# Leaving out TensorE's identity products in the steady rounds of a four-block transformer kernel

## The diff under test

The table of the identities for every sequence is emptied. The four products ahead of the second unit of maxima in ATTN0 (32 sequences) and the three ahead of the token shift in LOCAL0 (30 sequences) are gone, and with them TensorE's early wait for the one bank that they wrote. The table of both ends stays as it is.

```diff
-STEADY_FILLERS = {(ATTN0, "maxes", 1): (4, 3), (LOCAL0, "shift", 0): (3, 0)}
+STEADY_FILLERS = {}
 END_FILLERS = {
     (0, ATTN0): {("mix", 0): 7, ("mix", 1): 6},
     (1, ATTN0): {("maxes", 2): 5, ("mix", 0): 4},
...
```

## The computation

```python
x = x + attn0(layernorm(x))      # 16 heads of 8, softmax over all 256 keys
x = x + ffn0(layernorm(x))       # 128 -> 512, relu -> 128
x = x + attn1(layernorm(x))      # 16 heads of 8, rotary, causal, output projection
x = x + local_block(layernorm(x))
# local_block: two layers, each
#   h = shift_token(x); q, k, v = split(h @ wqkv)      # 8 heads of 64
#   q, k = rotary(l2norm(q) * qs), rotary(l2norm(k) * ks)
#   x = x + windowed_attention(q, k, v) @ wo           # windows of 64 and the one before
#   a, g = split((layernorm(shift_token(x)) * lg + lb) @ w1 + b1)
#   x = x + (a * gelu(g)) @ w2 + b2
```

## Baseline

| | before |
|---|---|
| median of 3 runs | 2946.95 us |
| the profiled execution: its own time / its span | 2951.99 us / 2950.3 us |
| busy: PE / DVE / ACT / POOL, share of the span | 90% / 78% / 72% / 53% |
| chain that ended last: PE / ACT / DVE / POOL | 50% / 28% / 11% / 4% |
| granted TensorE clock, mean of the execution | 0.976 |
| granted clock in each 200 us from 400 to 2600 us | 0.99 or 1.00 |
| granted clock, 100 to 200 us / 2800 to 2950 us | 0.81 / 0.89 |
| identity products (line 1030) in the execution | 340 |
| identity products of the steady table | 32 x 4 + 30 x 3 = 218 |

### Profiler output for the unedited kernel

The page is one execution under the profiler, slowest core; times in us unless marked ns, Lnnn a source line. Parts: engine busy times, 40 slices in busy tenths (PEclk is TensorE's granted clock), DMA queues, the critical chain, the costliest instruction groups (busy, mean ns, idle before and its releaser), DMA issues.

```text
span 2950.3 us, 68787 instructions
## 1 busy us (share of the span) xinstructions
PE 2662.8 (90%) x24276; PEld 1920.5 (65%) x24276; DVE 2306.6 (78%) x5760; ACT 2127.6 (72%) x5956; POOL 1577.1 (53%) x1749
## 2 busy tenths in 40 slices
PE   4678999999999999999999999999999999999887
PEld 2455666666666676666666666666676666666665
DVE  3457888888888888888888888888888888887763
ACT  2356787777777777777777777777777877777763
POOL 1034565565556556555655655555565555556652
PEclk7789999999999999999999999999999999999997
DMA  2000000000000000000000000000000000000000
GB/s 81 3 3 4 5 5 4 7 7 6 7 7 5 4 7 7 6 7 7 5 4 7 7 6 7 7 5 4 7 7 6 7 7 5 6 5 7 5 5 6
DMA packets 41985, 22.65 MB, mean 8 GB/s; under 512 B 21130, under 2 KB 40884, under 8 KB 41652
## 3 DMA queue, kind: packets, MB, share of 16 engines
q1 hardware_dynamic: 41652, 18.24, 2.2%
HBM read 9.86 MB, written 4.19 MB: 5 GB/s over the span
## 4 chain that ended last, share of the span: by engine, by line
PE 50%; ACT 28%; DVE 11%; POOL 4%; issue 3%; DMA 0%; POOLq 0%; SPq 0%; DVEq 0%; ACTq 0%
PE bank L1177 7%; ACT probs L756 7%; ACT P L788 6%; PE bank L1074 5%; PE bank L1257 5%; PE bank L1140 4%; DVE negmax L896 4%; PE bank L1188 4%; ACT rawP L788 3%; PE bank L1249 3%; PE bank L1118 2%; PE bank L1095 2%; PE bank L1162 2%; PE bank L1214 2%; PE bank L1208 2%
## 5 line engine op out<-in xcount | busy, mean ns | idle before, releaser
L756 ACT ACTIVATE probs<-bank 128x512 f32<-128x512 f32 (+1 forms) x1024 | 478.2, 566 | 200.5 <-PE bank L1118 199.5
L896 DVE TENSOR_REDUCE negmax<-bank 128x2 f32<-128x512 f32 (+1 forms) x896 | 549.8, 679 | 37.9 <-PE bank L1095 37.7
L1177 PE MATMUL bank<-wqkv_sb,hS 128*128 128x512 f32 x768 | 417.7, 629 | 51.1 <-ACT hS L725 28.5
L688 POOL TENSOR_TENSOR rn<-ss_kept,minus_half 128x16 f32<-128x16 f32 x128 | 373.0, 2914 | 7.5 <-DVE ss_kept L959 7.5
L633 POOL TENSOR_TENSOR veps<-moments,eps_tile 128x2 f32<-128x2 f32 x192 | 38.1, 198 | 571.6 <-DVE moments L848 571.6
L655 POOL TENSOR_SCALAR_AFFINE_SELECT probs<-probs 128x256 f32<-128x256 f32 x512 | 206.6, 427 | 218.9 <-ACT probs L756 218.8
L676 POOL TENSOR_TENSOR rawA<-rawA,rope_sb 128x512 f32<-128x512 f32 x128 | 165.1, 1289 | 281.8 <-ACT rawA L775 281.8
L1140 PE MATMUL bank<-probs,V 128*32 128x256 f32 (+1 forms) x4096 | 251.9, 364 | 17.2 <-POOL probs L655 12.0
L676 POOL TENSOR_TENSOR rawB<-rawB,rope_sb 128x512 f32<-128x512 f32 x128 | 178.9, 1398 | 113.9 <-ACT rawB L775 113.8
L945 DVE TENSOR_REDUCE ss<-P 128x8 f32<-128x512 f32 x256 | 174.4, 681 | 78.3 <-ACT P L772 78.2
L979 DVE TENSOR_REDUCE negmax<-bank 128x2 f32<-128x384 f32 (+1 forms) x384 | 206.8, 594 | 34.0 <-PE bank L1214 33.6
(11 more groups left out here) (140 smaller groups left out, 7131.9 us busy)
## 6 DMA issues: line engine op xcount, KB each, us to landing
xin<-x SPq DMA_DIRECT2D x32, 128.0 KB, 2.1
out<-xout SPq DMA_DIRECT2D x32, 128.0 KB, 1.8
feed_h<-YB SPq DMA_DIRECT2D x64, 63.5 KB
wqkv_sb<-wqkv SPq DMA_DIRECT2D x1, 1536.0 KB
feed_h<-YB SPq DMA_DIRECT2D x64, 0.2 KB
rawQ<-c_masks SPq DMA_DIRECT2D x1, 832.0 KB
w_sb<-w SPq DMA_DIRECT2D x1, 682.0 KB
w_sb<-w SPq DMA_DIRECT2D x2, 256.0 KB, 3.0
```

Of the source, the lines that this page charges most:

```text
L688: nc.gpsimd.tensor_tensor(rn[:, l, t].rearrange("p m h -> p (m h)"), ss_kept[:, l, t].rearrange("p m h -> p (m h)"), minus_half[:], ALU.po ...
L756: nc.scalar.activation(dst, src, ACT.Exp, scale=SCALE0 if k == ATTN0 else SCALE1)\
L896: nc.vector.reduce_max(negmax[:, k, t, head:head + 4 * many - 3:4], tile(u, e)[:, :].rearrange("p (h k) -> p h k", h=many), AX.X, negate=T ...
L1177: mm(tile(u)[:], hS[:, l, t * P:(t + 1) * P], wqkv2_sb[:, l, m * INNER:(m + 1) * INNER], start=True, stop=True).then_inc(has_filled(u), 1)
```

## On the chip

Change in run time: +0.62%.

| | before | after |
|---|---|---|
| median (runs) | 2947.38 us (5) | 2966.24 us (5) |
| lowest to highest | 2946.74 to 2950.72 us | 2961.72 to 2973.48 us |
| ratio, 95% interval | | 1.0062, 1.0046 to 1.0079 |
| the profiled execution: own time / span | 2951.99 / 2950.3 us | 2961.72 / 2960.0 us |

The kernel is 0.6% slower, though TensorE has 218 products less to make. First the page of the kernel after: busy time, share of the span and instructions of each engine, then the chain that ended last.

A forecast was written before the change was run, and what follows sets the result against it. TensorE was taken as the busiest engine, 90% of the span and half of the chain. Clock drops add 45 us; less deductions for rare drops and up to 5 us saved, plus a little for the start: 27 us more, 2974 us (2940 to 3015).

The forecast's parts named there:

- The identities lie on no path: Maxima and shift: the identities fill TensorE's waits, so deleting them saves at most 0.2 us a round, 5 us in 27.
- the strongest way to the other side: Clock holds at 1.00, earlier shift and freed slots save 0.3 us a round: 2939 us; faster by over 0.2%: 0.15.
- The clock drops more often: Without identities, larger holes at maxima and shift make TensorE's clock slip, about 1.7 us a round, 45 us in 27 rounds.
- About six drops in ten rounds at each of the two places: Steady rounds, at the maxima and at the shift: this share of clock drops, together 1.2 of a round.
- 1.4 us of each drop stay: Of 1.7 us full-clock time lost per drop, some 1.4 us lengthen the round, as idle time absorbs little.
- the chance that drops stay rare: Middle rounds: a deduction from the 45 us in case few clock drops come; its own size isn't given.
- a lower clock in the start: Start of the kernel: a little time added for a lower granted clock there; its size isn't given.

The follow-up runs named there:

- the second execution: The changed kernel run once more without an edit, beside the kernel before on one chip: 2964.36 us (7 runs), ratio 1.0061 (1.0042 to 1.0080).

## Afterwards

### Why the prediction was right in its direction, and where its terms were off

The cause of the slowdown is TensorE's clock. Without the identities TensorE stands idle for 1.5 us ahead of the second unit of maxima, and behind that hole the granted clock falls to 0.50, 1.2 GHz, for about 3.4 us. It did so in 9 of the 26 rounds in the middle of one execution and in 15 of 26 in another, against none in two executions of the kernel before. In most of these rounds, 9 and 11, it fell once more behind the token shift. A round without a drop lasts 85.70 us with the identities and without them; one with a drop at both places lasts 87.8 to 88.1 us. The middle grew by 18.0 us, from 2230.5 to 2248.5 us, and the median of all runs by 18.9 us. That the two are so close is in part chance: the two profiled executions differ by 9.7 us only, as the changed kernel's took 8.3 us less outside the middle.

**The identities lie on no path: right.** The prediction said that they fill waits and gave the deletion at most 0.2 us of a round. It saved nothing: the maxima began 1.96 us behind the unit before them and now begin 1.95 us behind it, the shift 1.91 us in both kernels. The hole at the maxima became the 1.5 us that it had forecast, the one at the shift 0.84 us where it had 0.65 us more. At the shift the prediction named the wait behind it, for ScalarE's hS, which is still 0.89 us; the hole is a wait ahead of it that the three identities had covered, for VectorE's YB. This is also why the strongest way to the other side, 0.3 us saved in each round, didn't come.

**The clock drops more often: right.** With the maxima's identities put back and only the shift's left out, the ratio was 1.0007 (0.9998 to 1.0016). With the shift's put back and only the maxima's left out it was 1.0030 (1.0019 to 1.0042). With two identities instead of four at the maxima it was 1.0019, and with the steady identities left out for the first and last four sequences only, 1.0003 (0.9991 to 1.0015). So most of the loss needs the hole at the maxima in the middle rounds, and the part that the shift's alone brings, five drops in the middle, isn't clear of the noise in the time.

**About six drops in ten rounds at each of the two places: the step that missed.** It took the two holes for equal and independent, and put 32 drops into 27 rounds. There were 18 and 26 in 26 rounds. At the maxima the share came out at 9 and 15 of 26 rounds, and at 14 of 26 with the shift's identities in place. At the shift it didn't: with its identities alone left out there were five drops. These five are owed to the missing identities, though the kernel before has one and three drops there by itself: its drops began 45.0 to 45.2 us behind the start of the round, the five 45.5 to 45.8 us behind it. The rest of the shift's drops, 9 of 9 and 11 of 11, came behind a drop at the maxima. That drop delays the shift by 0.9 us or a little more, and with the three identities in place such a second drop came in one round of fourteen.

**1.4 us of each drop stay: too much.** Each costs 1.7 us of full-clock time, as the one drop in the kernel before did. In the round's length a single one showed as 0.9 or 1.15 us at the maxima and 1.2 us at the shift, and a pair as 2.1 us in most rounds. The rest was taken up by idle time. Both terms were too large, by the number of drops (32 for 18 or 26) and by the price (1.4 for 1.0 to 1.07 us): 45 us where the middle grew by 18 us and in the second execution by 22.6 us against the kernel before on the same chip. That the forecast of 27 us more came close to the measured 18.9 us is luck: it is owed to what was taken off for the chance that drops stay rare, not to the sum. The little that was added for a lower clock in the start can't be told from the noise of the ends.

**Why one round has a drop and its neighbour, with the same work, has none.** The prediction had only a share of the rounds for this; the traces show what decides. In each of eight executions all changes of the clock lie on one even beat, to within 0.005 us. A round isn't a whole number of beats, so behind each round without a drop the beat falls 0.37 us earlier in the next. Without identities at the maxima a drop began behind them whenever the beat fell 17.55 to 19.41 us behind the start of the round, 39 times of 39, and for no other beat. With all four in place none of 67 beats there began one. A drop makes its round 0.9 us longer or more, which moves the beat earlier by as much again. That is why the rounds with drops in the first execution of the changed kernel lay 2, 3 or 4 apart, and why the count differs from one execution to the next. The Trainium skill says, in "TensorE: Matmul & The Clock Gate", section "What's actually happening", that the hardware judges TensorE's activity on a beat of its own that doesn't start with the kernel. The traces agree: counted from the first instruction, the beat stood 1.3 us apart in the two executions of the changed kernel.

What stays open is what the ends contribute: outside the middle the profiled executions took 711.2 to 722.5 us without an order that follows the change. Why a few drops behind the shift remain with its three identities in place, for beats from 45.0 to 45.2 us alone, isn't shown either.

### What to carry to other kernels

A matmul whose product nobody reads can be worth its place when it stands in a wait of TensorE that would be there anyway: here seven such products in a round of 86 us cost nothing and save 0.6%. Look for them by pairs of rows, the distance from the unit before a hole to the unit behind it, with and without them. Don't judge two holes apart from each other by one trace: list the drops of the clock by their place in the round, then leave out one filling at a time, since a drop at the first delays the second hole and can bring the one there. Compare the places and not the counts alone: five drops against three looked like nothing, but they stood elsewhere in the round.

### What the runs showed of the hardware

- Idle times of TensorE of 1.5 us, among dense work (94% busy over the 26 rounds before), are enough for the granted clock to fall to half in 14 of 26 rounds. With 0.66 us left idle there it fell in 6, with 0.2 us in none. All changes of the clock in an execution lie on one even beat, and whether a hole brings a drop hangs on where the beat finds it: with 1.5 us idle it fell at 39 of 39 beats in the stretch from 17.55 to 19.41 us of the round, with 0.2 us at none of 67. The Trainium skill tells in "TensorE: Matmul & The Clock Gate", section "A second HAM failure mode: psum-queue depth-cycling", of a kernel whose short but frequent idle times between groups of matmuls make the clock swing between its two levels. The traces agree, with 0.50 and 1.00 as the only levels held behind the holes.
- A drop can bring another 27 us later if the next hole isn't filled: 9 of 9 and 11 of 15 times, against 1 of 14 and 2 of 6 with it filled. It does so by delaying the next hole by 0.9 us or more: the same beats, 46.30 to 46.64 us into the round, began a drop in 16 of 16 rounds behind a first one and in none of four without it.
- The same program varies by the number of such drops: two executions of the changed kernel had 18 and 26 in the middle, and their own times were 2961.72 and 2978.79 us. A median over several runs is needed before a change of 0.3% can be seen.
